# Layer-0 attention: maxima rows in two transfers a phase, their split on POOL, another order of emptied value banks, lag 39

### Which function is being tuned?

```python
xn = _layernorm(x)                      # x: 1 x 1024 x 256
Q, K, V = proj(Wq, bq), proj(Wk, bk), proj(Wv, bv)   # 16 heads of 16
Q, K = _apply_rope(Q), _apply_rope(K)
scores = einsum('bhqd,bhkd->bhqk', Q, K) / sqrt(16)
scores = where(causal, scores, -inf)
att = einsum('bhqk,bhkd->bhqd', softmax(scores), V)
s = einsum('bsd,ed->bse', att, Wo) + bo
gate = silu(_qlinear(xn, wq_gate, s_gate)); up = _qlinear(xn, wq_up, s_up)
g = silu(_qlinear(gate * up, wq_down, s_down))
x = x + s * g                           # layer 1 follows
```

### What was edited?

- The maxima rows go from `m_rows` to `qz` by two DMAs a phase, one for the heads on each half of the partitions, in place of eight. For this `qz` has its query halves outermost, and maxima are kept in the order even heads, odd heads.
- The split of the negated maxima moves from VectorE (a copy and a subtraction for all heads) to POOL (a copy and a subtraction for each side). POOL does the first phase's between the products of the early gate and up results.
- ScalarE empties the value banks in the order 3, 0, 1, 2 (before: 3, 2, 1, 0), and the early products wait for theirs accordingly.
- `LAG` is 39 (before: 37); the weighting stays 6 steps behind.

```diff
-    LAG = 37
+    LAG = 39
     LAG_PV = LAG + 6
...
                 for p, (g, c) in enumerate(PHASES):
                     sp.wait_ge(m_done, p + 1)
-                    for hh in range(HG):
-                        pair, rows = where(p, hh)
-                        for n in range(2):
-                            at = n * HG * QBLOCKS + hh * QBLOCKS
-                            row = rows.start + 3 * DH0 + n
-                            sp.dma_start(f32(qz[row:row + 1, pair, c * HALF:c * HALF + HALF]),
-                                         m_rows[at:at + QBLOCKS, p % 2, :]).then_inc(m_placed[p % 2], 16)
+                    for side in range(2):
+                        row = 64 * side + 3 * DH0
+                        sp.dma_start(f32(qz[row:row + 2, c, HG // 2 * g:HG // 2 * (g + 1), :]),
+                                     m_rows[HG * QBLOCKS * side:HG * QBLOCKS * (side + 1), p % 2, :])\
+                            .then_inc(m_placed[p % 2], 16)
...
-                            pe.wait_ge(v_out, NV - e)
+                            pe.wait_ge(v_out, e + 2)
...
-                    pe.wait_ge(neg_lo_done, p + 1)
+                    pe.wait_ge(neg_lo_done, 2 * p + 2)
...
-                for b in reversed(range(NV)):
+                for b in (3, 0, 1, 2):
                     act.activation(vz[:, 2 * b:2 * b + 2, :, 0:DH0], V[b].rearrange("p (t h d) -> p t h d", t=2, h=H0),
                                    ACT.Copy).then_inc(v_out, 1)
...
+                def negated(p):
+                    side = [by_slot(neg[:, p % 2, HG // 2 * QBLOCKS * n:HG // 2 * QBLOCKS * (n + 1)]) for n in range(2)]
+                    hi, lo = ([in_order(neg_parts[:, p % 2, n, part, :]) for n in range(2)] for part in range(2))
+                    pool.wait_ge(neg_done, p + 1)
+                    if p >= 2:
+
+                        pool.wait_ge(m_ready, p - 1)
+                    for n in range(2):
+                        pool.tensor_copy(hi[n], side[n]).then_inc(neg_hi_done, 1)
+                    for n in range(2):
+                        pool.wait_ge(neg_hi_done, 2 * p + n + 1)
+                        pool.tensor_tensor(lo[n], side[n], f32(hi[n]), ALU.subtract).then_inc(neg_lo_done, 1)
+
                 for m in range(NC * FE):
+                    if e_banks(FIRST[1] - 1) // 2 == m:
+                        negated(0)
                     pool.wait_ge(e_out, 2 * m + 2)
                     pool.tensor_tensor(hid[:, m, :], up[:, m % 2, :], sg[:, m % 2, :], ALU.mult).then_inc(hid_done, 1)
+                for p in range(1, NP):
+                    negated(p)
...
-                        if step == end:
-                            dve.wait_ge(neg_done, p + 1)
-                            if p >= 2:
-
-                                dve.wait_ge(m_ready, p - 1)
-                            dve.tensor_copy(in_order(neg_parts[:, p % 2, 0:HG * QBLOCKS]), by_slot(neg[:, p % 2, :])).then_inc(neg_hi_done, 1)
-                        if step == end + 1:
-                            dve.wait_ge(neg_hi_done, p + 1)
-                            dve.tensor_tensor(in_order(neg_parts[:, p % 2, HG * QBLOCKS:]), by_slot(neg[:, p % 2, :]),
-                                              in_order(f32(neg_parts[:, p % 2, 0:HG * QBLOCKS])), ALU.subtract)\
-                               .then_inc(neg_lo_done, 1)
...
-            qz = s0.sb("qz", [P, H0 // 2, T], F32R)
+            qz = s0.sb("qz", [P, NC, H0 // 2, HALF], F32R)
```

More of the change, by code:

```diff
@@ L153, in rows_to @@
         def rows_to(b, t):
-            return (qz if b < 2 else kz)[:, 4 * (b % 2):4 * (b % 2) + 4, tok(t)]
+            at = slice(4 * (b % 2), 4 * (b % 2) + 4)
+            return qz[:, t * P // HALF, at, t * P % HALF:t * P % HALF + P] if b < 2 else kz[:, at, tok(t)]
         def halves(t, a):
@@ L453, in attention0 @@
         neg = s.sb("a0_neg", [P, 2, HG * QBLOCKS], F32)
-        neg_parts = s.sb("a0_neg_parts", [P, 2, 2 * HG * QBLOCKS], F32R)
+        neg_parts = s.sb("a0_neg_parts", [P, 2, 2, 2, HG // 2 * QBLOCKS], F32R)
         m_rows = s.sb("a0_m_rows", [2 * HG * QBLOCKS, 2, P], F32)
@@ L469, in attention0, with by_side @@
         t_ready, rinv_done, att_done = s.sem("a0_t_ready"), s.sem("a0_rinv_done"), s.sem("a0_att_done")
+        def by_side(hh):
+            return hh % 2 * HG // 2 + hh // 2
         def by_slot(x):
@@ L492, in _ @@
                     sp.wait_ge(m_done, p + 1)
-                    for hh in range(HG):
-                        pair, rows = where(p, hh)
-                        for n in range(2):
-                            at = n * HG * QBLOCKS + hh * QBLOCKS
-                            row = rows.start + 3 * DH0 + n
-                            sp.dma_start(f32(qz[row:row + 1, pair, c * HALF:c * HALF + HALF]),
-                                         m_rows[at:at + QBLOCKS, p % 2, :]).then_inc(m_placed[p % 2], 16)
+                    for side in range(2):
[3 more added lines that the diff above has]
+                            .then_inc(m_placed[p % 2], 16)
                 for n in range(2):
-                    sp.wait_ge(m_placed[n], 16 * 2 * HG * NP // 2)
+                    sp.wait_ge(m_placed[n], 16 * NP)
             @block.tensor
@@ L521, in pieces @@
                         diag = (i + 1) * P == k + w
-                        last = pe.matmul(bank[:, at:at + w], qz[rows, pair, i * P:i * P + P], kz[rows, pair, k:k + w],
+                        last = pe.matmul(bank[:, at:at + w], qz[rows, i // QBLOCKS, pair, i % QBLOCKS * P:i % QBLOCKS * P + P], kz[rows, pair, k:k + w],
                                          start=True, stop=not diag)
@@ L539, in scores @@
                     if n == FIRST[p]:
-                        pe.wait_ge(m_placed[p % 2], 16 * 2 * HG * (p // 2 + 1))
+                        pe.wait_ge(m_placed[p % 2], 16 * 2 * (p // 2 + 1))
                     if n < NR:
@@ L549, in scores @@
                     for j, q, w in EXP_UNITS[PHASES[p][1]][u]:
-                        last = pe.matmul(R[n % NR][:, at:at + w], kz[rows, pair, j * P:j * P + P], qz[rows, pair, q:q + w],
+                        last = pe.matmul(R[n % NR][:, at:at + w], kz[rows, pair, j * P:j * P + P],
+                                         qz[rows, q // HALF, pair, q % HALF:q % HALF + w],
                                          start=True, stop=q != j * P)
@@ L607, in maxima_transposed @@
                 def maxima_transposed(p):
-                    pe.wait_ge(neg_lo_done, p + 1)
+                    pe.wait_ge(neg_lo_done, 2 * p + 2)
                     bank = bank_free(("m", p))
-                    pe.transpose(bank[0:2 * HG * QBLOCKS, 0:P], f32(neg_parts[:, p % 2, :]), ident[:, :]).then_inc(m_ready, 1)
+                    pe.transpose(bank[0:2 * HG * QBLOCKS, 0:P], f32(neg_parts[:, p % 2, :, :, :]).rearrange("p s n r -> p (s n r)"), ident[:, :]).then_inc(m_ready, 1)
                 def heads_transposed(p):
@@ L664, in _ @@
                             if p >= 2:
-                                act.wait_ge(m_placed[p % 2], 16 * 2 * HG * (p // 2))
+                                act.wait_ge(m_placed[p % 2], 16 * 2 * (p // 2))
                             act.activation(m_rows[:, p % 2, :], A[ring_index["m", p] % NA][0:2 * HG * QBLOCKS, 0:P], ACT.Copy)\
@@ L694, in _ @@
                         dve.wait_ge(pieces_ready, step + 1)
-                        dve.tensor_reduce(part[:, c, g % 2, hh, slot:slot + w // P],
+                        dve.tensor_reduce(part[:, c, g % 2, by_side(hh), slot:slot + w // P],
                                           A[ring_index["S", step] % NA][:, 0:w].rearrange("p (b x) -> p b x", x=P), AX.X,
@@ L701, in _ @@
                             dve.wait_ge(max_done, end)
+                            if p >= 2:
+                                dve.wait_ge(neg_lo_done, 2 * (p - 1))
                             dve.tensor_reduce(neg[:, p % 2, :], part[:, c, g % 2, :, :]
```

### What did one profiled run look like?

One profiled execution on the slowest core, in us unless ns is written; L12 is line 12 of the kernel. 1 busy time (PEld: TensorE's weight loads), 2 busy tenths in 40 slices (PEclk: granted clock), 3 DMA queues, 4 the chain that ended last, 5 costly groups with the idle time before them and its releaser, 6 DMA issues. The chain is left out here.

```text
span 453.4 us, 8008 instructions; the slowest of 8 cores (436.0 to 453.4 us)
## 1 busy us (share of the span) xinstructions
PE 373.0 (82%) x2446; PEld 258.0 (57%) x2446; DVE 252.7 (56%) x519; ACT 197.5 (44%) x380; POOL 78.7 (17%) x85
## 2 busy tenths in 40 slices
PE   0469898998899799798787686786969799899997
PEld 0347786675456336445334575676857566556665
DVE  2669813677587577567200254454889835276640
ACT  0356663236466366365466421235323342354330
POOL 2259842321000000000000052020323204000000
PEclk9988995998699689879599686998889899999999
DMA  7520000000000000000000499300000000400000
GB/s 177 142 74 2 1 1 0 3 2 2 2 3 2 3 3 2 4 0 3 2 2 1 120 326 421 158 0 1 1 1 1 0 1 1 169 18 0 1 0 13
DMA packets 6919, 18.87 MB, mean 42 GB/s; under 512 B 1504, under 2 KB 4192, under 8 KB 6112
## 3 DMA queue, kind: packets, MB, share of 16 engines
q1 hardware_dynamic: 6880, 18.37, 12.4%
HBM read 18.11 MB, written 0.13 MB: 40 GB/s over the span
## 5 line engine op out<-in xcount | busy, mean ns | idle before, releaser
L660 ACT ACTIVATE a_prob<-v_raw 128x512 f32<-128x512 f32 (+1 forms) x160 | 80.3, 557 | 62.1 <-PE v_raw L550 32.1
L695 DVE TENSOR_REDUCE a_part<-a_A 128x4 f32<-128x512 f32 (+1 forms) x122 | 72.9, 633 | 33.9 <-PE a_A L530 19.7
L550 PE MATMUL v_raw<-qz,kz 64*128 64x512 f32 (+3 forms) x192 | 69.8, 460 | 14.7 <-DMA qz<-a_m_rows 8.2
L522 PE MATMUL a_A<-kz,qz 64*128 64x512 f32 (+3 forms) x146 | 52.6, 447 | 0.3 <-PEq L162 0.3
L550 PEld LDWEIGHTS v_raw<-qz,kz 64*128 64x128 f32 x192 | 35.3, 208 | 29.2 <-issue 28.7
L577 PE MATMUL a_O<-a_prob,vz 128*32 128x512 f32 (+3 forms) x384 | 44.8, 558 | 0.7 <-ACT a_prob L660 0.7
L522 PEld LDWEIGHTS a_A<-kz,qz 64*128 64x128 f32 x146 | 27.4, 210 | 22.5 <-issue 21.8
L695 DVE TENSOR_REDUCE a_part<-v_raw 128x4 f32<-128x512 f32 (+1 forms) x38 | 23.9, 628 | 18.9 <-PE v_raw L530 17.8
L1704 POOL TENSOR_TENSOR wkv_hi<-x_tok,zero 128x1024 fp32r<-128x1024 f32 x2 | 3.8, 1896 | 161.6 <-DMA x_tok<-in_wkv 161.6
L85 PE MATMUL m_bank<-f_w_hi,f_h_hi 128*128 128x256 f32 x48 | 15.7, 326 | 14.4 <-DVE wf_lo L1160 7.6
L557 PE MATMUL v_raw<-diag_mask_t,diag_ident 64*128 64x128 bf16 x128 | 26.5, 219 | 0.0
(11 more groups left out here) (239 smaller groups left out, 921.0 us busy)
## 6 DMA issues: line engine op xcount, KB each, us to landing
wq<-in_wq SPq DMA_DIRECT2D x1, 2048.0 KB, 22.7
a_wo<-in_wo SPq DMA_DIRECT2D x1, 2048.0 KB, 8.1
wd<-in_wd SPq DMA_DIRECT2D x1, 1792.0 KB, 20.7
wg<-in_wg SPq DMA_DIRECT2D x1, 1760.0 KB, 12.3
wu<-in_wu SPq DMA_DIRECT2D x1, 1760.0 KB, 16.9
wf<-in_wf SPq DMA_DIRECT2D x3, 384.0 KB, 5.9
first<-in_x_tok SPq DMA_DIRECT2D x4, 256.0 KB, 6.1
qz<-a_m_rows SPq DMA_DIRECT2D x64, 2.0 KB
```

Source lines behind the costliest of these rows:

```text
L522: last = pe.matmul(bank[:, at:at + w], qz[rows, pair, i * P:i * P + P], kz[rows, pair, k:k + w], start=True, stop=not diag)
L550: last = pe.matmul(R[n % NR][:, at:at + w], kz[rows, pair, j * P:j * P + P], qz[rows, pair, q:q + w], start=True, stop=q != j * P)
L660: act.activation(prob[:, n // HG % RING, hh, 0:w], R[n % NR][:, 0:w], ACT.Exp).then_inc(exp_done, 1)
L695: dve.tensor_reduce(part[:, c, g % 2, hh, slot:slot + w // P], A[ring_index["S", step] % NA][:, 0:w].rearrange("p (b x) -> p b x", x=P), AX.X,
```

### What were the times without the change?

| | us |
|---|---|
| time, median of 3 runs | 453.78 (451.56 to 456.64) |
| the profiled execution's own time | 454.95 |
| its span on the slowest core | 453.4 (cores: 436.0 to 453.4) |
| TensorE matmuls busy | 373.0 (82%) |
| VectorE busy | 252.7 (56%) |
| ScalarE busy | 197.5 (44%) |
| POOL busy | 78.7 (17%) |

### Faster or slower?

Run time went down by 3.1%.

| | before | after |
|---|---|---|
| time, median of 4 runs each, us | 454.74 (451.56 to 456.64) | 441.25 (439.80 to 443.78) |
| ratio to before, 95% interval | | 0.9693 (0.9630 to 0.9757) |
| span of the profiled execution, slowest core, us | 453.4 | 439.7 |
| its cores, us | 436.0 to 453.4 | 418.3 to 439.7 |

The kernel is 3.1% faster, about 14 us.

The account below looks back on a forecast made before the run. The prediction took TensorE as the limit in the layer-0 attention and summed 453.8 - 8.2 (waits) + 2 (longer pipeline ends and clock) = 447.6 us, with a range of 443.5 to 452.

Parts of the forecast that it names:

- The waits, 8.2 us: Layer-0 attention: TensorE's four waits a run for the maxima rows, longest 2.5 us, should all vanish, saving 8.2 us.
- the estimate that two cost 1.1 us a phase: Issue of the maxima-row transfers: two take about 1.1 us a phase against 4.6 us for eight; rows land 3.4 us earlier.
- The clock, 2 us to be given back: TensorE's clock, granted at 0.87 in the attention stretches shown, may be granted less without pauses: 2 us taken off the gain.
- The lag, 1.6 us of slack: Lag 39 puts two more steps, 0.8 us each, between the maxima's transpose and their use: about 1.6 us more.
- The ends of the pipeline, a few tenths: The two longer ends of the attention pipeline were to cost a few tenths of a us.
- The value banks and the split on POOL, little: The value-bank order and two small operations moved off VectorE, which has room, were to give little.
- The rival to the forecast: POOL's split, four dependent operations, comes 2.7 us late in some seven phases: 19 us more, 464 us; slower by over 1%: 0.08.

### Why was the prediction wrong?

I forecast 447.6 us, 6 us faster, in a range of 443.5 to 452. The kernel took 441.25 us, 14 us faster. The direction held and the mechanism of the waits held; the term of the clock had the wrong sign.

**The main cause, in one sentence.** Two transfers a phase land the maxima rows before TensorE needs them, which removes four pauses of 1.2 to 2.5 us and with them the half clock that followed them; with eight transfers put back in place of two and nothing else changed (at lag 37 in both kernels), the ratio to the kernel before rose from 0.9592 to 0.9924, 3.3% or 15 us, about twice the 8.2 us of the pauses.

**The waits, 8.2 us: right.** I forecast that earlier transfers and the longer lag would remove all four waits. All four are gone, and the transfers alone are enough. TensorE's list of waits no longer names the transfers, and an issue of 610 ns in place of 573 ns is close to the estimate that two cost 1.1 us a phase.

**The clock, 2 us to be given back: wrong, and the step that failed.** I took the granted 0.87 as a level that TensorE keeps when busy, supposed that one without pauses would be granted less, and added 2 us. It was a mean of full clock and of half clock behind the pauses. On core 2 before, TensorE paused for 2.5 us up to 151.6 us, and the 8 us that followed ran at 0.50. Two measurements size it. In one execution of the kernel before, the stretch between the first exponent scores and the last pieces took 114.3 us at a mean clock of 0.86 on core 2 and 105.6 us at 0.98 on core 3, with the same work and nearly the same waits: 8.7 us, and 3.2 us more behind the last pieces. And with useless matmuls put into the four pauses of the kernel before, with nothing done to bring the rows earlier, the kernel was 1.8% faster, 8.0 us (4 to 12 by the interval), with that stretch at 105.2 to 107.9 us. So the term was not +2 but about -8 us. The pause is not always followed by the fall: it was on seven cores behind each of the last three pauses, and on core 3 behind none of them. The slowest core, which the time is taken from, is one of the seven.

The Trainium skill, page "TensorE: Matmul & The Clock Gate", section "HAM oscillation — how this bites in real kernels", describes a kernel whose TensorE falls to half clock after each wait for a DMA, so that a wait costs its own time and more. The trace here agrees: pauses of 2.0 to 2.7 us were followed by stretches at 0.50 on seven of eight cores, which about doubled the price of the waits.

**The lag, 1.6 us of slack: right in size, but not needed.** With lag 39, the POOL split and the bank order, but eight transfers, the slowest core's waits came to 2.9 us in place of 8.2, the longest 1.0 us in place of 2.5. With two transfers and lag 37 there was no wait left either, and the kernel took 432.4 to 435.1 us, a ratio of 0.9592 (0.9527 to 0.9657) against 0.9693 (0.9630 to 0.9757) for the change as made. These intervals overlap a little, and a fourth execution with lag 37 took 439.4 us, about as long as the change as made; with it the ratio would be about 0.962. With one useless matmul a step put behind the last pieces of both kernels, lag 39 was again slower, 462.5 to 467.6 us against 457.5 to 458.6 us. So lag 39 brought nothing beside the two transfers and probably cost some 3 to 5 us. In each of five executions of the change as made at least one core took 437 us or more, with a mean clock of 0.914 or less; with lag 37 that was so in one of four. So the cost seems to be that some core falls to half clock in the tail more often; why the lag should change that is not shown.

**The ends of the pipeline, a few tenths: right at full clock, with a loss by the clock that I left out.** I allowed a few tenths for two steps more at the end. The tail, from the last pieces to the last exponent scores, took 30.0 us at full clock on the fastest core, and 29.6 us with lag 37. But on the slowest core it took 43.6 us at a mean clock of 0.56. The slowest core before had taken 32.6 us there, so 11 us of the gain were given back on the core that sets the time. The same fall stood in the trace with lag 37, with tails of 43.3 and 43.4 us on two cores, so it does not need lag 39. I first held that TensorE's waits for ScalarE let the clock fall there. With one extra matmul a step in the tail, TensorE was busy 19.88 of 20 us and the clock still fell, on every core, with the tail at 53.8 us and more. Why it falls there is open.

**The value banks and the split on POOL, little: nothing in the sum, some 3 us measured.** With lag 37 and eight transfers put back, what was left of the change gave 0.8% (0.3 to 1.3%). The gain lies ahead of the first exponent scores, where the first early product waits 1.5 us for its bank in place of 2.5 us, and less half clock follows this wait. This pause, too, had a price in clock that I did not count. The rival to the forecast, a POOL split that comes 2.7 us late in each phase, did not happen: POOL's operations on 8 columns take 189 to 202 ns, and TensorE waited 0.5 us for them in all.

The sum as the runs have it: -8 (waits) - 8 (clock behind them) - 3 (banks and POOL) + 5 (lag 39, with the tail) = -14 us, as measured. The last term is the least certain: it is the difference of the ratios 0.9693 and 0.9592, and so makes the sum close.

### What carries over to other kernels?

A mean clock below full is no constant to multiply with: look at the stretches behind each pause of TensorE, and compare cores of one execution that had the same pauses with and without the fall. Where a fall follows a pause, price the pause at its own length and the loss at half clock behind it, and test it by filling the pause with useless matmuls, as was done here. When two parts of a change remove the same wait, try each alone: the second may only cost.

### What did the runs show of the hardware?

The same pause of 2.5 us, in one execution of one program, was followed by 8 us at half clock on core 2 and by full clock on core 3. In the tail of the attention TensorE ran at a mean clock of 0.56 on one core and 1.00 on another of the same execution, with pauses of only 0.3 and 0.6 us ahead of the fall, and keeping TensorE busy 19.88 of 20 us there did not hold the clock.
